# Attention on one core: the rows of negated maxima are copied by ScalarE, and the static order of the engines is planned with longer handovers

**Profile.** How to read it: one execution, slowest core, us unless ns; L and a number is a source line. 1 busy time by engine, 2 the same in 40 slices (tenths; PEclk the granted TensorE clock), 3 DMA queues, 4 the chain that set the end, 5 groups by cost and what they waited for, 6 DMA issues and landing times. The chain is left out here.

```text
span 5249.5 us, 84897 instructions
## 1 busy us (share of the span) xinstructions
PE 4533.9 (86%) x21170; PEld 2147.2 (41%) x21170; DVE 4434.7 (84%) x7671; ACT 3646.7 (69%) x8666; POOL 1498.8 (29%) x2053
## 2 busy tenths in 40 slices
PE   6888888778788999899898898998989998499998
PEld 2333333345663233333233333333333332378887
DVE  5999999966556999999999999999999997476654
ACT  4555555522433899999999999999999998344443
POOL 3666666633001011111111111111111111344432
PEclk8999999999888899999999999999999999699999
DMA  3444434420004010011101100011101000212121
GB/s 121 132 131 130 130 130 131 133 76 27 1 23 98 1 15 13 4 15 15 14 3 16 15 13 8 11 15 14 15 4 15 13 3 3 85 62 65 58 64 53
DMA packets 201600, 246.20 MB, mean 47 GB/s; under 512 B 82980, under 2 KB 112551, under 8 KB 197687
## 3 DMA queue, kind: packets, MB, share of 16 engines
q1 hardware_dynamic: 198118, 234.55, 16.9%
q10 hardware_dynamic: 3024, 6.34, 0.4%
HBM read 219.07 MB, written 21.76 MB: 46 GB/s over the span
## 5 line engine op out<-in xcount | busy, mean ns | idle before, releaser
L1441 DVE TENSOR_REDUCE a_neg_c<-a_S 128x1 f32<-128x512 f32 x4096 | 2493.8, 683 | 49.8 <-PE a_S L1491 42.7
L1415 ACT ACTIVATE a_S<-a_S,a_neg_c 128x512 f32<-128x512 f32 (+3 forms) x2304 | 1518.0, 663 | 102.7 <-DVE a_neg_c L1441 99.0
L1491 PE MATMUL a_S<-a_k,a_q 96*128 96x512 bf16 x4096 | 1290.2, 394 | 226.0 <-ACT a_S L1415 158.5
L1425 ACT ACTIVATE a_prob<-a_B 128x512 f32<-128x512 f32 (+3 forms) x2304 | 1312.6, 598 | 145.1 <-PE a_B L1505 143.7
L1505 PE MATMUL a_B<-a_q,a_k 99*128 99x512 bf16 (+3 forms) x2304 | 799.1, 369 | 62.4 <-ACT a_prob L1425 41.9
L1491 PEld LDWEIGHTS a_S<-a_k,a_q 96*128 96x128 bf16 x4096 | 345.5, 99 | 1119.0 <-ACT a_S L1415 881.5
L1377 POOL TENSOR_TENSOR a_prob<-a_prob,a_keep 128x128 f32<-128x128 f32 x512 | 227.2, 454 | 1717.2 <-ACT a_prob L1425 1712.8
L400 DVE TENSOR_TENSOR_SCAN m_h<-m_dA,m_h_end,m_dBx 128x512 f32<-128x512 f32 x512 | 626.2, 1266 | 33.9 <-PE m_Y L499 20.9
L253 POOL TENSOR_TENSOR m_h<-m_h,m_crep 128x1024 f32<-128x1024 f32 x256 | 602.4, 2353 | 37.8 <-POOL m_h_end L249 1.9
L499 PE MATMUL m_Y<-m_h,ident 128*128 128x512 f32 x1024 | 502.4, 624 | 100.8 <-POOL m_h L253 100.7
L1415 ACT ACTIVATION_READ_ACCUMULATOR a_S<-a_S,a_neg_c 128x1 f32 x2304 | 559.5, 243 | 0.0
(11 more groups left out here) (323 smaller groups left out, 6107.0 us busy)
## 6 DMA issues: line engine op xcount, KB each, us to landing
m_brep<-bc_states SPq DMA_DIRECT2D x256, 256.0 KB, 3.2
m_crep<-bc_states SPq DMA_DIRECT2D x256, 256.0 KB, 3.2
x_cw<-expert_weights SPq DMA_DIRECT2D x128, 256.0 KB, 3.2
parts<-p_parts SPq DMA_DIRECT2D x48, 256.0 KB, 2.5
a_q<-parts SPq DMA_DIRECT2D x96, 128.0 KB, 6.3
a_k<-parts SPq DMA_DIRECT2D x96, 128.0 KB, 7.0
X<-in_L_attn_x SPq DMA_DIRECT2D x4, 1024.0 KB, 10.8
tail_x<-in_x_tiles SPq DMA_DIRECT2D x8, 512.0 KB, 3.9
```

Of the source, the lines that this page charges most:

```text
L1415: nc.scalar.activation(ps, ps, ACT.Exp, bias=neg_c[:, b, i, c:c + 1], accum_out=sums_c[:, b, i, c:c + 1]).then_inc(low_summed, 1)
L1425: nc.scalar.activation(prob[:, x % RING, 0:w], ring_bank("block", x)[:, 0:w], ACT.Exp).then_inc(prob_ready, 1)
L1441: nc.vector.tensor_reduce(neg_c[:, b, i, c:c + 1], S[S_BANK[x]][:], AX.X, ALU.max, negate=True).then_inc(unit_max, 1)
L1491: nc.tensor.matmul(S[S_BANK[x]][:], q[0:QK_ROWS, b, i * P:(i + 1) * P], k[0:QK_ROWS, b, c * KC:(c + 1) * KC], start=True, stop=True).then_ ...
```

**Timings so far.**

| | before |
|---|---|
| time, median of 3 (lowest to highest) | 5257.04 us (5248.06 to 5258.39) |
| the profiled execution, its own time | 5251.23 us |
| its span in the trace | 5249.5 us |
| busy, whole span | PE 86%, DVE 84%, ACT 69%, POOL 29% |
| busy, 2000 to 2500 us (attention) | PE 449.74, DVE 489.82, ACT 465.28, POOL 71.18 of 500 us |
| maxima (L1441), all 16 heads | 4096 instructions, 2493.8 us busy |

**Task.**

```python
# embedded: 1 x 4096 x 256, 16 heads of 16 features
qk = jnp.einsum('bhqd,bhkd->bhqk', q, k)
qk = qk / jnp.float32(np.sqrt(s))
p = jax.nn.softmax(qk, axis=-1)
mask = jnp.triu(jnp.ones((s, s), dtype=p.dtype), k=0)
p = p * mask
z = jnp.einsum('bhqk,bhkd->bhqd', p, v)
```

**Change tried.** The copy of a group's three rows of negated maxima goes from VectorE's list to the head of ScalarE's, with the same waits and the same signal. Ties in the planning go to the copy ahead of ScalarE's exponentials. The assumed latencies of the four engines grow from 270, 180, 150 and 150 ns to 400, 300, 250 and 250 ns, and the assumed length of a maximum from 598 to 609 ns, so the lists of all four engines come out anew.

```diff
-    kinds = {"pe": ("row", "turn", "unit", "block", "value"), "act": ("low", "exp", "weight"),
-             "dve": ("negate", "rowcopy", "zcopy", "zraw", "max", "total"),
+    kinds = {"pe": ("row", "turn", "unit", "block", "value"), "act": ("rowcopy", "low", "exp", "weight"),
+             "dve": ("negate", "zcopy", "zraw", "max", "total"),
              "pool": ("split", "mask", "lift", "part", "zout", "vnext")}
-    latency = {"pe": 270, "act": 180, "dve": 150, "pool": 150}
-    length = {"unit": 222, "max": 598, "negate": 110, "split": 2500, "row": 260, "rowcopy": 600, "zcopy": 600,
+    latency = {"pe": 400, "act": 300, "dve": 250, "pool": 250}
+    length = {"unit": 222, "max": 609, "negate": 110, "split": 2500, "row": 260, "rowcopy": 600, "zcopy": 600,
...
+                    elif kind == "rowcopy":
+                        act.wait_ge(neg_T, FREE + h * NCH + TURN[x] + 1)
+                        nc.scalar.copy(q[QK_ROWS:, b, x * CH:(x + 1) * CH],
+                                       ring_bank("row", x)[QK_ROWS:ROWS, :]).then_inc(row_ready, 1)
...
-                    elif kind == "rowcopy":
-                        dve.wait_ge(neg_T, FREE + h * NCH + TURN[x] + 1)
-                        nc.vector.tensor_copy(q[QK_ROWS:, b, x * CH:(x + 1) * CH],
-                                              ring_bank("row", x)[QK_ROWS:ROWS, :]).then_inc(row_ready, 1)
```

**Estimate beforehand.** VectorE bounds the attention layer before, ScalarE after: 164.3 us of work plus some 5 idle gives 169.3 us a head, 2.7 less, 43 over 16 heads; other layers unchanged, so 5257 - 43 = 5214 us, range 5155 to 5262.

**Effect.** The edit saved 0.92% of the run time.

The changed kernel takes 5206.03 us, median of 4 runs (5202.26 to 5209.91), against 5255.93 us (median of 4) for the kernel before on the same chips: ratio 0.9908, 95% interval 0.9891 to 0.9925. That is 49.9 us less.

A forecast was written before the change was run, and what follows sets the result against it.

The forecast's parts named there:

- VectorE sets the pace, and the copy costs it 5.6 us a head: Attention layer: VectorE is busy 167.7 of a head's 172.0 us; losing eight copies of 0.70 us leaves it 162.1.
- The copy on ScalarE costs 4.6 us a head: Attention layer: eight copies at 578 ns add about 4.6 us a head to ScalarE's 159.7 us of work.
- ScalarE becomes the fuller engine, with a floor of 164.3 us a head: Attention layer: ScalarE is fuller by 2 us; a head's floor falls from 167.7 us by 3.4, 54 over 16 heads.
- The full engine will be idle for some 5 us a head: Attention layer: ScalarE idles some 5 us a head, against the limiting engine's 4.3 before, so a head takes 169.3 us.
- The longer handovers save waits: Attention layer's lists: longer assumed handovers space dependent work further apart and save some waits, bounded by score and block banks; no size.
- That the load could be moved apart from the lists: Attention layer: moving the copies lowers a head's floor by 3.4 us, 54 over 16 heads; new lists should save some waits.
- The way to a slower kernel: Attention layer: ScalarE's in-order list keeps it idle 12.3 us, a head takes 176.6, kernel about 5331; slower by over 0.2%: 0.14.

**Why the prediction came true, and where it was off.**

**The main cause.** The kernel is faster because eight copies a head leave VectorE, the engine that was full, and the fixed lists of all engines are made for it. Neither half gains by itself: with the copy moved and every other piece of work left in its old order the kernel took 5256.7 us, and with the new order and the copy put back on VectorE 5309.7 us, against 5252.4 us for the kernel before beside these runs. With the figures of the plan held equal (new latencies, 609 ns), planning and doing the copy on ScalarE instead of VectorE takes the kernel from 5292.9 to 5206.0 us, 87 us; with the old latencies and 609 ns from 5283.0 to 5209.9 us, 73 us. Over 16 heads that is 5.4 and 4.6 us a head, near to what VectorE's busy time fell by in each of these pairs, 5.8 us a head. (Unless said otherwise, busy and idle times a head are those of the stretch from 2000 to 4000 us of the traces.) The difference to the kernel before is smaller, 49.9 us, because the lists of before were a tight set, with VectorE idle for 4.4 us a head; every other set of this study left it idle for 6.5 to 7.7 us, and the lists of before themselves left it idle for 10.4 us once the copy was moved. The change moves VectorE from 167.8 us busy and 4.4 idle to 162.8 and 7.3: 5.0 us off, 2.9 back, 2.1 a head, 34 us over 16 heads, by this reading of the windows, of the 38.0 us by which the attention layer is shorter in the traces (2796.7 to 2758.7 us).

**VectorE sets the pace, and the copy costs it 5.6 us a head.** That its load set a bound is borne out by the two pairs of kernels at equal figures; that it was not the only bound, by the copy moved alone, which gained nothing. The price, from the mean of one copy, 0.70 us, was right at equal figures of the plan: there VectorE's busy time over the whole program fell by 89.3 and 92.8 us for 128 copies, 5.6 and 5.8 a head. From the kernel before to the changed one it fell by only 74.3 us, 4.6 a head (5.0 in the windows): in the kernel before the same work on VectorE took less busy time (4434.7 us) than in the other three kernels with the copy there (4441.4 to 4454.8 us). So the price of the same eight copies read 4.6 to 5.8 us a head, by the lists around them.

**The copy on ScalarE costs 4.6 us a head.** Right against the kernel before: 577 ns each, and 73.1 us more busy time for 128, 4.6 us a head. In the pairs at equal figures ScalarE's busy time grew by only 60.4 and 60.1 us, 3.8 a head. No load of a table stands in ScalarE's list between 1700 and 4400 us in either trace. That agrees with the Trainium skill, "ScalarE: Activation LUTs", section "Table sets: the hidden batching unit", by which copy comes in every set as filler, so that a copy between exponentials switches nothing. The Trainium skill, "ScalarE: Activation LUTs", section "What ACT_TABLE_LOAD costs", gives 186 ns and 0.833 ns a column for an ACTIVATE with immediate scale and bias, by which 512 columns would be an estimated 612 ns. The trace has 577 ns, and the trace decides.

**ScalarE becomes the fuller engine, with a floor of 164.3 us a head.** Right in place and size: it is busy 163.7 us of a head, VectorE 162.8, and in the trace of the changed kernel there are stretches (2789.7 to 2793.9 us) in which ScalarE has no gap while VectorE waits 0.34 us for scores. But the lower floor was no gain by itself: with the copy moved in the old order ScalarE was busy for 163.9 us of a head too, and the time stayed.

**The full engine will be idle for some 5 us a head.** This term of the sum was too small: ScalarE is idle for 6.4 us, so a head takes 170.1 us and not 169.3, and the trace gains 38.0 us in the attention layer where 43 were forecast. VectorE's waits for scores grew, to 61.2 us from 29.2 in 2000 us. ScalarE frees banks that these scores need, and TensorE's matmuls waited for such a bank for 128.0 us in 2000 us, 115.3 before; that each delay of one engine is now a wait of the other is read from this and not shown by a run of its own. That the timed difference, 49.9 us, came so near to the forecast 43 is in part luck: of the 45.4 us between the two traces, 7.5 us lie ahead of the attention layer, where nothing was changed.

**The longer handovers save waits.** Here a step failed. ScalarE's waits for block scores did shrink, from 90.7 to 35.7 us in 2000 us. But with the old latencies and everything else of the change they shrank nearly as far, to 42.3 us, and the kernel took 5209.9 us against 5206.0, no difference beyond the intervals. With the copy on VectorE the new figures of the plan made it slower, 5292.9 us: ScalarE's wait for block scores halved (90.7 to 47.4 us) and its wait for maxima doubled (51.9 to 114.6 us). The new length of a maximum was no gain either. In the kernel before, 609 ns in place of 598 cost 30 us, although 609 ns is the truer number (2493.8 us busy for 4096 maxima). In the changed kernel the old 598 ns gave 5195.7 us, 10 us less, which the intervals do not quite part (ratios 0.9892, 0.9876 to 0.9909, and 0.9908, 0.9891 to 0.9925). The plan with the truer number is not the better plan.

**That the load could be moved apart from the lists.** The prediction took the lower floor as a gain in itself and the lists as a refinement. With the copy moved and every engine's other work left in its old order the kernel took 5256.7 us, as before: VectorE was 5.4 us a head less busy and 6.0 more idle, waiting for the work that the old order put next. The change did both, and so the forecast held although its reason was incomplete.

**The way to a slower kernel** was that ScalarE's idle time is its own, stays at 12.3 us and makes a head 176.6 us. It fell from 12.5 us in the longer stretch to 6.4. With the copy moved in the old order it was 8.9 us, so 3.6 us of it were slack that the copies could fill, and the other 2.5 us went with the new order: part of it did come from the order, as this way had it.

The Trainium skill, "PSUM — Partial Sum Buffer", section "Engine vs sequencer instructions", calls the queues of ScalarE, VectorE and GpSimd strictly first in, first out. The traces agree for VectorE: with the copy moved and the old order kept, its waits for TensorE's last values and turns rose from 7.3 to 44.5 us in 2000 us, and in one of them, 0.64 us long and ending at 2553.63 us, a unit of scores further down its list had been ready since 2552.49 us.

What the plan itself expects bears on this. `head_order`, run with each kernel's own figures, arrives at a head of 166.4, 169.4 and 164.4 us with the old latencies (the kernel before, the same with 609 ns, the change with the old latencies), where the traces have 172.3, 174.8 and 169.5. With the new latencies it arrives at 174.4, 169.1 and 167.8 us (the new figures with the copy on VectorE, the change, the change with 598 ns), where the traces have 175.2, 170.1 and 168.9. So the longer handovers made the plan's own forecast good to about 1 us, without making its order better, and planned for ScalarE instead of VectorE at equal figures a head is 5.4 and 5.0 us shorter in the plan, 5.1 and 5.3 in the traces.

What stays open: why one set of lists is better than another of its kind. Two sets differ in some 600 to 900 of the about 1070 places of a head, and no run here takes them apart.

**What to carry to other kernels.**

When two engines are nearly full and their order is fixed ahead of time, moving work from the fuller one can pay only together with an order made for it, as here; test the move with the old order and the new order without the move, as each half alone showed nothing or a loss here (5257 and 5310 us against 5252). Price the move by the busy time that the engine would lose in a pass, and set against it that the new order may be less tight than the old one: 5.0 us off and 2.9 back here. With the copy on VectorE the orders differed by up to 41 us, 30 of them for 11 ns in one assumed figure, so compare several orders of each kind before a figure is believed to matter.

**What was not expected of the hardware.**

The recorded length of a ScalarE instruction can grow without its pace changing. From the kernel before to the changed one the mean `exp` went from 598 to 630 ns over the whole attention layer and the mean read of the sum (the short instruction behind each `low`) from 243 to 272 ns, yet ScalarE's busy time grew by no more than the 128 copies (73.1 us). In the changed kernel, from 2789.68 us on, four `low` instructions in a row are recorded with 0.71, 0.72, 0.74 and 0.76 us, while their starts stay 1.14 us apart. A longer mean is not a slower engine there; starts and busy time tell. What makes the records grow stays open: that ScalarE is fuller is not enough, as with the new figures of the plan and the copy on VectorE the mean `exp` was 628 ns with ScalarE idle for 15.1 us of a head.
